# Selective scan in a hybrid network: three banks for the B rows, the product issued ahead of the scan, later sums over states

## What was changed

The B rows use three banks, by a fixed list (B_SLOT), and B_BACK says how many steps back the bank was last used. VectorE issues the product of step j+1 ahead of scan j. pY has one bank; the first sums of a chunk, which step 5 began, are now at steps 7 (state 0), 8 (1 and 2) and 9 (3 and 4), and from step 10 on the order is as before. The gate moves from step 5 to step 4, and so does the matmul with D that closes the sum.

```diff
@@ -910,6 +910,11 @@
     NPR = 7
     C_AHEAD = 3
     LAG = 5
+
+    B_SLOT = [0, 1, 2, 0, 2, 1, 2, 0, 1, 2, 0, 1, 2, 0, 1, 2]
+    B_BACK = [3, 3, 3, 3, 2, 4, 2, 4, 3, 3, 3, 3, 3, 3, 3, 3]
+
+    SUMS = {5: (), 6: (), 7: (0,), 8: (1, 2), 9: (3, 4)}
     CLAMP = -40.0
     assert T % NDA == T % NPR == T % 2 == 0
 
@@ -944,8 +949,9 @@
         yv = sb("yv", [P, CH])
         stats, mv, mom = sb("stats", [C, NCH, 6]), sb("mv", [C, 2]), sb("mom", [C, 2])
         gv, rs = sb("gv", [P, 4]), sb("rs", [P, 3])
-        pB, pC, pY, pJ = ([ctx.enter_context(nc.psum_tensor(f"mb_{n}{i}", [P, 512], F32)) for i in range(2)]
-                          for n in ("pB", "pC", "pY", "pJ"))
+        pB, pC, pJ = ([ctx.enter_context(nc.psum_tensor(f"mb_{n}{i}", [P, 512], F32)) for i in range(k)]
+                      for n, k in (("pB", 3), ("pC", 2), ("pJ", 2)))
+        pY = ctx.enter_context(nc.psum_tensor("mb_pY", [P, 512], F32))
         block = ctx.enter_context(nc.Block())
 
         def cols(c):
@@ -1191,7 +1197,7 @@
                 if n == 0:
                     v.wait_ge(du_r, NCH * b + q + 1)
                 v.wait_ge(b_r, T * b + j + 1)
-                wide = pB[j % 2][:, 0:CH]
+                wide = pB[B_SLOT[n]][:, 0:CH]
                 v.tensor_tensor(wide, du[:, SLOT[q], :], wide, ALU.mult).then_inc(dbu_r, 1)
 
             def scan(b, j):
@@ -1202,7 +1208,7 @@
                 after(v, prod_r, J - N_ST + 1)
                 if q > 0:
                     v.wait_ge(scan_r, J - N_ST + 1)
-                v.tensor_tensor_scan(h[:, n, :], dA[:, j % NDA, :], pB[j % 2][:, 0:CH],
+                v.tensor_tensor_scan(h[:, n, :], dA[:, j % NDA, :], pB[B_SLOT[n]][:, 0:CH],
                                      h[:, n, CH - 1:CH] if q > 0 else 0.0, ALU.mult, ALU.add).then_inc(scan_r, 1)
 
             def gate(b, q):
@@ -1210,7 +1216,7 @@
                 after(v, out_ps, g)
                 v.wait_ge(z_r, g + 1)
                 v.wait_ge(yD, g + 1)
-                v.tensor_tensor(yv[:, :], Z[:, UZ_SLOT[q], :], pY[q % 2][:, 0:CH], ALU.mult).then_inc(gated, 1)
+                v.tensor_tensor(yv[:, :], Z[:, UZ_SLOT[q], :], pY[:, 0:CH], ALU.mult).then_inc(gated, 1)
 
             def add(b, q):
                 v.wait_ge(xres_in, 16 * b + 16)
@@ -1220,14 +1226,16 @@
 
             def step(b, j, prev, more):
                 q, n = j // N_ST, j % N_ST
-                input_term(b, j)
+                nxt = later(b, j + 1, more)
+                if nxt:
+                    input_term(*nxt)
                 scan(b, j)
                 before, nxt = chunk_before(b, q, prev), next_chunk(b, q, more)
                 if nxt and n == 2:
                     clamp_u(*nxt)
                 if nxt and n == 3:
                     clamp_z(*nxt)
-                if before and n == 5:
+                if before and n == 4:
                     gate(*before)
                 if nxt and n == 12:
                     project_delta(*nxt)
@@ -1257,6 +1265,7 @@
                 clamp_u(0, 0)
                 clamp_z(0, 0)
                 project_delta(0, 0)
+                input_term(0, 0)
 
             def finish(b):
                 gate(b, NCH - 1)
@@ -1324,8 +1333,8 @@
             def spread_b(b, j):
                 q, n = j // N_ST, j % N_ST
                 pe.wait_ge(s_done, NCH * b + q + 1)
-                after(pe, scan_r, T * b + j - 1)
-                pe.matmul(pB[j % 2][:, 0:CH], S.sel_bc[:, n, :], bc[0:96, SLOT[q], :], start=True, stop=True).then_inc(b_r, 1)
+                after(pe, scan_r, T * b + j - B_BACK[n] + 1)
+                pe.matmul(pB[B_SLOT[n]][:, 0:CH], S.sel_bc[:, n, :], bc[0:96, SLOT[q], :], start=True, stop=True).then_inc(b_r, 1)
 
             def spread_c(b, j):
                 q, n = j // N_ST, j % N_ST
@@ -1336,13 +1345,13 @@
             def sum_states(b, j):
                 q, n = j // N_ST, j % N_ST
                 if n == 0:
-                    after(pe, gated, NCH * b + q - (1 if q else 0))
+                    after(pe, gated, NCH * b + q)
                 pe.wait_ge(prod_r, T * b + j + 1)
-                pe.matmul(pY[q % 2][:, 0:CH], S.ident[:, :], prod[:, j % NPR, :], start=(n == 0), stop=False)\
+                pe.matmul(pY[:, 0:CH], S.ident[:, :], prod[:, j % NPR, :], start=(n == 0), stop=False)\
                     .then_inc(y_r, 1)
 
             def skip(b, q):
-                pe.matmul(pY[q % 2][:, 0:CH], S.D_diag[:, :], U[:, UZ_SLOT[q], :], start=False, stop=True).then_inc(yD, 1)
+                pe.matmul(pY[:, 0:CH], S.D_diag[:, :], U[:, UZ_SLOT[q], :], start=False, stop=True).then_inc(yD, 1)
 
             def step(b, j, prev, more):
                 q, n = j // N_ST, j % N_ST
@@ -1351,12 +1360,13 @@
                 if to_spread:
                     spread_c(*to_spread)
                 before, nxt = chunk_before(b, q, prev), next_chunk(b, q, more)
-                if before and n == LAG:
+                if n >= LAG:
+                    for k in SUMS.get(n, (n - LAG,)):
+                        sum_states(b, N_ST * q + k)
+                elif before:
+                    sum_states(before[0], N_ST * before[1] + N_ST + n - LAG)
+                if before and n == LAG - 1:
                     skip(*before)
-                if j >= LAG:
-                    sum_states(b, j - LAG)
-                elif prev is not None:
-                    sum_states(prev, T + j - LAG)
                 if nxt and n == 0:
                     project_u(*nxt)
                 if nxt and n == 1:
```

## What the kernel has to compute

```
deltaA  = exp(delta[..., None] * A)               # 128 channels x 16 states
deltaBu = delta[..., None] * B[:, :, None, :] * u[..., None]
def step(state, inp):
    dA, dBu, c_t = inp
    state = dA * state + dBu
    y = einsum('bdn,bn->bd', state, c_t)
    return (state, y)
_, ys = lax.scan(step, init, (deltaA, deltaBu, C))    # over the 3136 positions
y = ys + u * D
y = y * silu(res)
```

## Where the time went without the edit

| | |
|---|---|
| time, median of 3 | 15286.08 us (15277.0 to 15288.0) |
| the profiled execution | 15291.34 us, span 15289.3 us |
| granted TensorE clock, mean | 0.925 |
| Mamba scans, first and last start | 1320.3 (7 chunks to an image, 32 images) and 8788.4 us |
| 5300 to 7600 us: VectorE busy | 2089.20 us |
| 5300 to 7600 us: TensorE busy | 1903.86 us, clock 0.96 |
| 5300 to 7600 us: ScalarE, GpSimd busy | 1646.75 us, 1467.20 us |

### Its profile

How to read it: one execution, slowest core, us unless ns; L and a number is a source line. 1 busy time by engine, 2 the same in 40 slices (tenths; PEclk the granted TensorE clock), 3 DMA queues, 4 the chain that set the end, 5 groups by cost and what they waited for, 6 DMA issues and landing times. The chain is left out here.

```text
span 15289.3 us, 185264 instructions
## 1 busy us (share of the span) xinstructions
PE 12058.1 (79%) x44790; PEld 5250.0 (34%) x44790; DVE 10273.8 (67%) x14313; ACT 9273.1 (61%) x16769; POOL 6943.8 (45%) x6145
## 2 busy tenths in 40 slices
PE   3425888888888888888888878883988878888889
PEld 1212333333333333333333334441445533333333
DVE  5547899999899999999998944445133344444444
ACT  1336777777677777777777645552555546666666
POOL 3403666666666666666666622220222223333334
PEclk9767999999999999999999999996988889999999
DMA  3312000000000000000000011112511111111111
GB/s 134 139 63 82 17 13 13 17 9 17 17 9 17 17 9 17 10 16 17 9 17 17 5 49 51 51 47 69 186 62 46 45 38 37 39 35 35 35 35 32
DMA packets 82382, 602.97 MB, mean 39 GB/s; under 512 B 16383, under 2 KB 32186, under 8 KB 40378
## 3 DMA queue, kind: packets, MB, share of 16 engines
q1 hardware_dynamic: 74736, 566.64, 12.1%
q0 software_dynamic: 2304, 25.69, 0.4%
q10 hardware_dynamic: 4394, 1.13, 0.0%
HBM read 310.02 MB, written 206.32 MB: 34 GB/s over the span
## 5 line engine op out<-in xcount | busy, mean ns | idle before, releaser
L1418 POOL TENSOR_TENSOR mb_hC<-mb_state,mb_C 128x448 f32<-128x448 f32 x3584 | 4058.6, 1135 | 2407.2 <-DVE mb_state L1205 2143.0
L1205 DVE TENSOR_TENSOR_SCAN mb_state<-mb_dA,mb_state,mb_pB 128x448 f32<-128x448 f32 x3072 | 3523.5, 1147 | 374.1 <-DVE mb_pB L1195 75.8
L1341 PE MATMUL mb_pY<-mb_hC,ident 128*128 128x448 f32 x7168 | 3423.8, 559 | 101.9 <-DVE mb_yv L1213 101.0
L1089 ACT ACTIVATE mb_dA<-mb_delta,Aneg 128x448 f32<-128x448 f32 x3584 | 2378.2, 664 | 215.7 <-DVE mb_delta L1186 215.7
L1195 DVE TENSOR_TENSOR mb_pB<-mb_du,mb_pB 128x448 f32<-128x448 f32 x3584 | 2191.9, 612 | 202.0 <-PE mb_pB L1328 135.7
L1094 ACT ACTIVATE mb_C<-mb_pC 128x448 f32<-128x448 f32 x3584 | 1917.9, 535 | 604.6 <-PE mb_pC L1334 508.5
L1328 PE MATMUL mb_pB<-mb_bc,sel_bc 96*128 96x448 bf16 x3584 | 1298.0, 362 | 894.5 <-DVE mb_state L1205 876.9
L2525 POOL TENSOR_TENSOR me_t<-me_t,me_y 128x448 f32<-128x448 f32 x896 | 1035.0, 1155 | 1891.0 <-DVE me_y L2511 1891.0
L2511 DVE SCALAR_TENSOR_TENSOR me_y<-me_pY,moe_b,me_cwide 128x448 f32<-128x448 f32 x896 | 611.6, 683 | 1487.3 <-PE me_pY L2309 1300.9
L2361 ACT ACTIVATE me_hid<-me_pH,moe_b 128x448 f32<-128x448 f32 x1792 | 1073.1, 634 | 837.5 <-PE me_pH L2297 836.7
L1341 PEld LDWEIGHTS mb_pY<-mb_hC,ident 128*128 128x128 f32 x7168 | 1408.1, 197 | 354.5 <-DVE mb_yv L1213 123.4
(11 more groups left out here) (479 smaller groups left out, 18229.0 us busy)
## 6 DMA issues: line engine op xcount, KB each, us to landing
me_x_stack<-me_x SPq DMA_DIRECT2D x128, 392.0 KB, 7.1
xe_x<-in_x_dram SPq DMA_DIRECT2D x16, 1568.0 KB, 6.5
dw_x<-in_x_dram SPq DMA_DIRECT2D x16, 1568.0 KB, 9.1
h_conv<-dw_h SPq DMA_DIRECT2D x16, 1568.0 KB, 6.1
hs_h<-h_conv SPq DMA_DIRECT2D x16, 1568.0 KB, 7.7
h_pointwise<-pw_h POOLq DMA_DIRECT2D x16, 1568.0 KB, 5.4
h2s_h<-h_pointwise SPq DMA_DIRECT2D x16, 1568.0 KB, 7.6
mb_raw<-h_pointwise SPq DMA_DIRECT2D x32, 784.0 KB, 9.9
```

The costliest lines, as they stand in the source:

```text
L1089: a.activation(dA[:, j % NDA, :], delta[:, SLOT[q], :], ACT.Exp, scale=S.Aneg[:, n:n + 1]).then_inc(exp_r, 1)
L1205: v.tensor_tensor_scan(h[:, n, :], dA[:, j % NDA, :], pB[j % 2][:, 0:CH], h[:, n, CH - 1:CH] if q > 0 else 0.0, ALU.mult, ALU.add).then_in ...
L1341: pe.matmul(pY[q % 2][:, 0:CH], S.ident[:, :], prod[:, j % NPR, :], start=(n == 0), stop=False)\
L1418: g.tensor_tensor(prod[:, j % NPR, :], h[:, j % N_ST, :], cs[:, j % NPR, :], ALU.mult).then_inc(prod_r, 1)
```

## On the chip

Slower: a run takes 3.4% more time than it did.

The changed kernel took 15808.19 us (median of 4, 15807.99 to 15809.5), the kernel before 15281.54 us beside it. The ratio is 1.0345, with a 95% interval of 1.0327 to 1.0363: slower by 527 us, or 2.35 us for each of the 224 chunks.

A forecast was written before the change was run, and what follows sets the result against it. The prediction took the recurrence to be bound by VectorE, busy in 2,089 of 2,300 us. Its terms summed as 15,286 - 610 - 64 + 220 = 14,832 us, given as 14,830 us, between 14,680 and 15,080.

The forecast's parts named there:

- Product ahead of the scan: In the recurrence, issuing product j+1 before scan j cuts each of 3,584 steps from 1.76 to 1.59 us, about 610 us.
- The stand (idle wait) of TensorE at the start of an image: At an image's first sum, TensorE's 3.26 us gate wait goes; 2 us for each of 32 images, 64 us gained.
- The spread of B: In steps 7 to 12, pressed sums beside projections make TensorE fall behind: 1 us for each of 224 chunks, 220 us lost.
- The rival: Thin steps 5 and 6 halve TensorE's clock, late sums run slow: 670 us more, near 15,500 us; slower given 0.07.

The follow-up runs named there:

- the try through SBUF: The kernel before with product j+1 ahead of scan j, written to four SBUF buffers, sums still starting at step 5: 16142.26 us, ratio 1.0554.

## Afterwards

### Why the prediction was wrong

The main cause of the slower kernel: after the change TensorE is late with the spread of B, and VectorE idles 6.0 us before its products in each chunk of 16 steps, nearly all of it waiting for B, where it idled 0.9 us. That is 5.03 us x 224 chunks = 1,127 us given back for a gain of 2.85 us x 224 = 638 us. Two things make TensorE late: a loop of waits through ScalarE, for moving one decay out of it took 350 us off, and the sums that were moved to later steps, for starting them a step earlier took 406 us more. The kernel was forecast at 14,830 us (14,680 to 15,080) and took 15,808 us.

- **Product ahead of the scan, 610 us: right.** A step was to fall from 1.76 to 1.59 us by losing the wait of the scan for its own product. (The instructions it was read from give 0.69 - 0.51 = 0.18 us a step, which would be 645 us.) Undisturbed steps take 1.57 us, the idle time before scans went from 315.8 to 0.6 us in 5 ms, and the gain is 638 us.
- **The stand (idle wait) of TensorE at the start of an image, 64 us: the wait is gone.** The idle time that TensorE spent on the gate ahead of its first sum, 68.4 us in 5 ms before, is zero. Its worth in the whole was not measured by itself.
- **The spread of B has as much room as before, and falls behind by only 1 us a chunk, 220 us: this step failed.** It measured 5.03 us. I had compared the room of B's own bank (one scan and one product on either side) and not the whole list that TensorE works through in order. Two things in that list were missed or made too small; they follow. Even that room is not the same for all states: B_BACK is 2 for states 4 and 6, so that only a clamp or the gate lies between the scan that frees the bank and the product. This cost VectorE nothing directly (0.02 us a chunk before products 4 and 6), but the 1.89 us stand of TensorE in step 6 is this wait, for scan 4.
- **Missed: a loop through ScalarE.** VectorE's delta, after scan 12, releases the next chunk's first decay; the copy of C is behind that decay in ScalarE's list, the spread of C needs the copy, and the spread of B for product 15 is behind the spread of C. Before, two products and two scans lay on VectorE between delta and product 15; with the product ahead it is one fewer of each. The loop no longer fits: TensorE stands 2.46 us, and VectorE 1.70 us, in the chunk looked at. With that decay issued behind the copy, and nothing else altered, the changed kernel took 15,458 us, 350 us less.
- **Too small: the late sums.** Steps 5 and 6 are left with spreads alone, and steps 7 to 9 get five sums, the last two beside a projection. The late sums put alone into the kernel before, with the one bank for the sum and the earlier gate that they need, made it 283 us slower; there the clock fell at the same steps with two banks for B and the product behind the scan. Given the moved decay, starting the sums at step 6 took the kernel from 15,458 to 15,052 us, 406 us; keeping the sums late and giving TensorE unread matmuls in the thin steps took it to 15,234 us, 224 us. So part of this cost is the clock, and part is work in the wrong steps at full clock; 224 of 406 us for the clock is an estimate, as the earlier sums also mend a part of it.
- **The rival, dismissed with 7%: its mechanism was there, its price too high, and it was not the whole.** It said that the clock would fall after the thin steps and the late sums would run at half speed into the projections, cost 670 us more and end near 15,500 us. Matmuls that nobody reads, put into the thin steps, took nearly all of this fall away and gave back 194 us, or 224 us with the decay moved. The kernel took 15,808 us all the same, as the loop, which the prediction had nowhere, came on top, and so did what the bunched sums cost at full clock. The argument against the rival was that the stand would be 2 us and not the 3.26 us after which the clock fell before. The stand is 1.89 us in the chunk shown, and the clock falls in every chunk. In the 4 us from 5028 to 5032 TensorE was busy 0.49 and 0.73 us, at a clock of 1.00 and 0.95; then it was at 0.50:

```profile
5028.00:5030.00 2.00, 0.49 (x3) 0.05 (x1) 2.00 (x4) 1.23 (x2) 1.13 (x1) 1.00 0.00 0
5030.00:5032.00 2.00, 0.73 (x3) 0.29 (x3) 1.98 (x4) 2.00 (x5) 1.14 (x1) 0.95 0.00 0
5032.00:5034.00 2.00, 1.96 (x4) 0.96 (x5) 2.00 (x3) 2.00 (x4) 1.41 (x2) 0.50 0.00 0
```

The page "TensorE: Matmul & The Clock Gate" of the Trainium skill, in its section "What's actually happening", says that the gate goes by how busy the engine has been recently. By that rule, the trace agrees: the fall came after a stretch of little work, with no long stand in it. The trace of the kernel before shows the like, and the prediction overlooked it: from 3270 to 3274 us TensorE was busy 2.20 us, with no stand over 1.16 us, and the clock fell to 0.50 then.

```profile
3270.00:3274.00 4.00, 2.20 (x7) 1.06 (x7) 3.41 (x5) 4.00 (x8) 3.73 (x5) 0.95 0.00 0
3274.00:3276.00 2.00, 2.00 (x4) 0.94 (x4) 1.91 (x3) 0.67 (x2) 1.67 (x2) 0.50 0.00 0
```

```profile
3271.53 0.35 PE L1328 MATMUL mb_pB<-mb_bc,sel_bc 96*128 96x448 bf16 x1 [1.16 <-DVE mb_state L1205]
```

So a shorter stand was no ground for 7%, and a thin stretch that comes round in every chunk deserved far more.

What stays open: even with the moved decay and the earlier sums, products wait 437.6 us in 5 ms, 2.8 us a chunk against 0.9 before. No run took the projections of steps 9 to 12 apart, and no clean run has the product ahead with the sums as they were, since in this kernel three banks of B leave one for the sum; the try through SBUF was slowed by something else.

### What to carry to other kernels

When the engine at the limit is made faster, redraw every loop that passes through it, not only the buffer that was changed: each in-order list on the way counts with all that stands ahead of the one instruction. A gain of 0.18 us a step was worth 638 us, and one decay in front of one copy took back 350 of it. And work that is off the limit should be moved with an eye to the steps where TensorE is left with little and those where its work is doubled, since the clock and the next waits are paid there.

### What the runs showed of the hardware

- TensorE's clock fell to its lower level (0.50 of 2.4 GHz, so 1.2 GHz) without a long stand: in the changed kernel after 1.22 us of work in 4 us, with no stand over 1.89 us, and in the kernel before after 2.20 us of work in 4 us, with no stand over 1.16 us. Elsewhere in the kernel before a stand of 1.51 us (ahead of the spread at 4977.27) left it at 1.00, so the length of one stand does not tell by itself. Nine matmuls a chunk that nobody reads raised the clock of the Mamba block from 0.88 to 0.94 and took 194 us off.
- A scan with both operands in SBUF and a GpSimd multiply slow each other: 1147 to 1488 ns and 1136 to 1427 ns in the mean, 1.79 us for a scan that met one. The 209 scans of that run that met no work of GpSimd had a median of 1.14 us. With one operand in PSUM the scan stayed at 1.14 to 1.15 us in every other run. The page "SBUF — State Buffer" of the Trainium skill says in its section "SBUF: two separate sides" that VectorE with two SBUF inputs and GpSimd contend for one port pair that is held for a whole instruction. By that rule, the trace agrees in direction; the scan begun at 5026.55 took 0.64 us longer, where waiting for GpSimd's end (5026.25 + 1.14) would have been 0.84 us.
- Instructions of VectorE that wait for nothing overlap a little: in the changed kernel a scan starts 0.53 us after a product of 0.62 us (5047.80 to 5048.33).
